# Block-sparse attention with a gated feed-forward: a finish of seven quarter products, routing moved into it, and sums over up to four units

### What is the reference?

```python
# x: [2, 2048, 1024] fp32; 32 query heads of 32, 8 key heads; blocks of 64
xn = layernorm(x)
q, k, v = split(xn @ w_qkv.T + b_qkv); q, k = rope(q), rope(k)
probs = softmax(where(causal & (16 local blocks | every 8th key block), q @ k.T / 32, min))
s = (probs @ v) @ w_dense.T + b_dense                    # "dense", 1024 x 1024
H = xn @ W.T + b                                         # "gate", 1024 x 1024
z = xn @ A                                               # rank 32
H_slice = H[:, 1::2, :8];  d_slice = z[:, 1::2] @ LiMEs.T
logits = 0.5 * H_slice / max|H_slice| + 0.5 * d_slice / max|d_slice|   # maxima over all tokens
p = softmax(logits); w = p * sigmoid((p - second largest p) / 0.5); w /= sum(w)
delta = (z * (repeat(w, 2) @ LiMEs)) @ Bmat * 0.5
out = x + s * silu(H + delta)
```

### What was edited?

- `finish` goes over the output in groups of 512 tokens, and each half of a group (128 rows of the upper and 128 of the lower half, 1024 columns) is made of seven products of quarter size instead of eight (Winograd's form of Strassen's method). VectorE forms four sums of the inputs and the low halves, ScalarE the high halves; six combinations of products are made on VectorE. All dense results are written to HBM first; then all gates are computed, and dense results and x are loaded back for the end of the sum.
- The sums of the weights are formed in `project` by GpSimd, and 56 pieces are split there where there were 32. x transposed and the context go to HBM as fp32, no longer as two halves.
- `route` is gone as a stage: its steps stand between the products of `finish`.
- Up to four units of probabilities are added for one sum (GROUP), GpSimd does one multiplication for a context where it did two and a subtraction, and the order of instructions in attention is made anew from the changed constants.

```diff
-GROUP = 3
+GROUP = 4
 OUTW = 512
-GATE_LEAD = 3
+HT = TG // 2
+KU = KC // 2
+PARTS = 7
 ...
-COPY_OUT, TURN_DVE, SPLIT_POOL, PLACING = 540.0, 700.0, 3800.0, 4000.0
+COPY_OUT, TURN_DVE, SPLIT_POOL, PLACING = 540.0, 700.0, 1300.0, 4000.0
 ...
+                        made = SUMS0 + step_of(r, s) * 4
+                        if f == 2:
+                            pool.wait_ge(out_loaded, 32 * step_of(r, s) + 32)
+                            nc.gpsimd.tensor_tensor(sums[:, 0, :], quarters[:, 0, 1, :], quarters[:, 0, 0, :],
+                                                    ALU.subtract).then_inc(sums_done, 1)
 ...
-            route(nc, limes, stages, both, ident32, pair_odd, zstack, load_group, banks)
 ...
-                nc.gpsimd.tensor_tensor(c_hi[k][:, :], context[k][:, :], total[k][:, :], ALU.mult)
-                nc.gpsimd.tensor_tensor(scaled[:, :], context[k][:, :], total[k][:, :], ALU.mult).then_inc(scaled_done, 1)
-                pool.wait_ge(scaled_done, n)
-                nc.gpsimd.tensor_tensor(c_lo[k][:, :], scaled[:, :], c_hi[k][:, :],
-                                        ALU.subtract).then_inc(c_lo_done, 1)
+                nc.gpsimd.tensor_tensor(scaled[k][:, :], context[k][:, :], total[k][:, :], ALU.mult).then_inc(scaled_done, 1)
 ...
+    A11, A12, A22, S1, S2, S3, S4 = range(PARTS)
+    W11, W21, W22, T4, T1, T2, T3 = range(PARTS)
+    PRODUCTS = ((S1, T1), (S3, T3), (A11, W11), (S2, T2), (A12, W21), (A22, T4), (S4, W22))
 ...
+            def load_ins(q, half):
+                n = 2 * (q - QUADS) + half
+                if n == 0:
+                    for i in range(TILES):
+                        sp.wait_ge(stored[i], 16 * QUADS)
+                    sp.wait_ge(low_done, STEPS)
+                    sp.wait_ge(hi_copied, 2 * STEPS)
+                    sp.wait_ge(result_done, TILES * QUADS)
+                if n >= INS:
+                    before = QUADS + (n - INS) // 2
+                    sp.wait_ge(result_done, TILES * before + (4 if (n - INS) % 2 == 0 else 3))
+                sp.dma_start(dense_in[n % INS], d_v[row_tile(q, half)]).then_inc(in_loaded[n % INS], 16)
+                sp.dma_start(xres[n % INS], x_v[row_tile(q, half)]).then_inc(in_loaded[n % INS], 16)
 ...
+            for q in range(2 * QUADS):
+                more = q // 2 + 1 < 2 * STEPS
+                g, k = q // 2 + 1, 2 * (q % 2)
+                scale = SCALES[is_gate(q)]
+                if more:
+                    high(g, k)
+                if is_gate(q - 1):
+                    gate(q - 1, C12)
+                if q:
+                    store(q - 1, C22)
+                    store(q - 1, C21)
+                act.wait_ge(multiplied, products(q, 1))
+                if q:
+                    act.wait_ge(combined, 6 * (q - 1) + E_AT)
+                nc.scalar.activation(s5[:, :], SB5[q % 2][:, :], ACT.Copy, scale=scale).then_inc(copied, 1)
+                if more:
+                    high_sums(g, k)
+                    high(g, k + 1)
+                if q:
+                    store(q - 1, C12)
+                act.wait_ge(multiplied, products(q, 3))
+                if q:
+                    act.wait_ge(combined, 6 * (q - 1) + U_AT)
+                nc.scalar.activation(s1[:, :], SB1[:, :], ACT.Copy, scale=scale).then_inc(copied, 1)
 ...
+            def add_up(g, k):
+                n = g * KU + k
+                a11, a21 = raw[n % RAWS][:, 0, 0:HT], raw[n % RAWS][:, 0, HT:TG]
+                a12, a22 = raw[n % RAWS][:, 1, 0:HT], raw[n % RAWS][:, 1, HT:TG]
+                to = sums[n % SUMS]
+                dve.wait_ge(raw_loaded[n % RAWS], 16 * (n // RAWS + 1))
+                nc.vector.tensor_tensor(to[:, 0, :], a21, a22, ALU.add).then_inc(sums_done, 1)
+                nc.vector.tensor_tensor(to[:, 2, :], a11, a21, ALU.subtract).then_inc(sums_done, 1)
+                dve.wait_ge(sums_done, 4 * n + 1)
+                nc.vector.tensor_tensor(to[:, 1, :], to[:, 0, :], a11, ALU.subtract).then_inc(sums_done, 1)
+                dve.wait_ge(sums_done, 4 * n + 3)
+                nc.vector.tensor_tensor(to[:, 3, :], a12, to[:, 1, :], ALU.subtract).then_inc(sums_done, 1)
 ...
+                if more:
+                    add_up(g, k)
+                if is_gate(q - 1):
+                    gated(q - 1, 2, C21)
+                if more:
+                    low(g, k)
+                dve.wait_ge(multiplied, products(q, 2))
+                dve.wait_ge(copied, 2 * q + 1)
+                combine(p57, SB7, scale, s5)
+                if more:
+                    add_up(g, k + 1)
+                if is_gate(q - 1):
+                    gated(q - 1, 3, C12)
+                dve.wait_ge(multiplied, products(q, 3))
+                dve.wait_ge(copied, 2 * q + 2)
+                dve.wait_ge(combined, 6 * q + E_AT)
+                combine(p157, SB1, scale, p57)
+                if more:
+                    low(g, k + 1)
+                dve.wait_ge(multiplied, products(q, 4))
+                combine(p16, SB6, scale, s1)
 ...
+            def multiply(q, n, bank, start, weights_at, last):
+                g, at = q // 2, q % 2
+                m, w = PRODUCTS[n]
+                for k in range(KU):
+                    for j, (part, half) in enumerate(((0, 0), (0, 1), (1, 0))):
+                        mm = nc.tensor.matmul(bank[:, :], mats[g % 2][part][:, k, m, at * P:(at + 1) * P],
+                                              weights_at[:, k, half, :], start=(start and k == 0 and j == 0),
+                                              stop=(last and k == KU - 1 and j == 2), skip_group_check=True)
+                return mm
 ...
+                    if n == 0 and q >= 2:
+                        pe.wait_ge(combined, 6 * (q - 2) + C12_AT)
+                    if n == 1 and q:
+                        pe.wait_ge(combined, 6 * (q - 1) + C21_AT)
+                    if n == 2 and q:
+                        pe.wait_ge(first_out, q)
+                    if n == 3 and q:
+                        pe.wait_ge(combined, 6 * (q - 1) + C22_AT)
+                    if n == 4:
+                        if i is not None:
+                            mix(i)
+                        pe.wait_ge(copied, 2 * q + 2)
+                        pe.wait_ge(combined, 6 * q + F_AT)
+                    if n == 5:
+                        pe.wait_ge(combined, 6 * q + E_AT)
+                    mm = multiply(q, n, bank, n < 4, weights_at, n in (3, 4, 5, 6) and not gate)
+                    if gate and n >= 4:
+                        mm = adapt(q, *((0, 0), (1, 0), (0, 1))[n - 4], bank)
+                    mm.then_inc(multiplied, 1)
+                    if gate and n == 4:
+                        pe.wait_ge(combined, 6 * q + U_AT)
+                        adapt(q, 1, 1, SB6).then_inc(adapted, 1)
 ...
```

More of the change, by code:

```diff
@@ L438, in mk_recurrent_d1 @@
[L438 to L453, removed]
+        project(nc, x, w1, b_qk, b_v, rope, consts, limes_t, adapter_out, b_ffn, w_out, q_parts, k_parts, xt_parts,
+                v_parts, w_parts, z_parts, ident32, ident_bf, pair_odd, mask_q, mask_k, mask_early, mask_late,
+                both, bstack, banks)
@@ L564, in project @@
         Z_AT, DELTA_AT = 8, 11
+        Z_STORE = 6
         def following(r, s):
@@ L1667, in finish @@
-        gate_full = sem("gate_full")
-        dense_full = sem("dense_full")
+        raw = [sb(f"quarters{i}", [P, 2, TG], F32) for i in range(RAWS)]
+        sums = [sb(f"sums{i}", [P, 4, HT], F32) for i in range(SUMS)]
+        mats = [[sb(f"mats{i}_{part}", [P, KU, PARTS, HT], F16) for part in range(2)] for i in range(2)]
+        w_spare = sb("w_spare", [P, KU, 2, OUTW], F16)
+        s5 = sb("s5", [P, OUTW], F32)
+        s1 = sb("s1", [P, OUTW], F32)
+        p57 = sb("p57", [P, OUTW], F32)
@@ new lines, in finish @@
+        u, logits, work, probs, equal, weights = small[0:6]
+        rows = [small[6][:, i * NTOK:(i + 1) * NTOK] for i in range(8)]
+        m1, m2, ties = rows[0:3]
+        lim, tops, top_all, half_inv = small[7][0:E, 0:RANK], small[7][:, 32:34], small[7][:, 34:36], small[7][:, 36:38]
+        bias = shared[:, 2, :]
+        z_in = [shared[0:RANK, 3, i * TG:(i + 1) * TG] for i in range(2)]
+        zp = [shared[0:RANK, 4, i * TG:(i + 1) * TG] for i in range(2)]
+        w_t = shared[0:E, 5, 0:TG]
@@ new lines, in by_token @@
+        def by_token(t):
+            return t.rearrange("p (t e) -> p t e", e=E)
+        ROUTEB = banks[0:3]
+        SB5 = banks[3:5]
+        SB7, SB1, SB6 = banks[5], banks[6], banks[7]
+        raw_loaded = [sem(f"raw_loaded{i}") for i in range(RAWS)]
+        sums_done = sem("sums_done")
+        hi_done = sem("hi_done")
+        lo_done = sem("lo_done")
+        w_loaded = [sem(f"gate_w_loaded{i}") for i in range(PARTS)]
+        multiplied = sem("multiplied")
+        adapted = sem("adapted")
@@ new lines, in finish @@
+        bias_loaded = sem("bias_loaded")
+        lim_loaded = sem("lim_loaded")
```

(203 more changed lines are left out.)

628 lines of the change are left out of this document (292 added, 336 removed).

### What does the profiler show before the change?

How to read it: one execution, slowest core, us unless ns; L and a number is a source line. 1 busy time by engine, 2 the same in 40 slices (tenths; PEclk the granted TensorE clock), 3 DMA queues, 4 the chain that set the end, 5 groups by cost and what they waited for, 6 DMA issues and landing times. The chain is left out here.

```text
span 3074.8 us, 65582 instructions
## 1 busy us (share of the span) xinstructions
PE 2919.7 (95%) x21567; PEld 1384.3 (45%) x21567; DVE 1755.4 (57%) x3009; ACT 1285.4 (42%) x2886; POOL 1595.9 (52%) x682
## 2 busy tenths in 40 slices
PE   5999999868999999999999999999999999999999
PEld 3555555423444444444444444444444444444444
DVE  6767767666767766766767677677666011111111
ACT  3222222225656666656666566666566000000000
POOL 1222222206878878878878788788788111111111
PEclk9999999959999999999999999999999999999999
DMA  8333332324201220222022112211220522221400
GB/s 261 131 130 131 131 132 101 108 30 119 42 19 31 41 45 7 43 42 41 12 42 41 27 23 41 45 17 33 42 41 12 215 106 108 107 106 62 152 25 31
DMA packets 137257, 221.06 MB, mean 72 GB/s; under 512 B 15041, under 2 KB 97089, under 8 KB 132738
## 3 DMA queue, kind: packets, MB, share of 16 engines
q1 hardware_dynamic: 123138, 183.69, 22.8%
q10 hardware_dynamic: 13824, 33.56, 3.0%
HBM read 131.46 MB, written 85.46 MB: 71 GB/s over the span
## 5 line engine op out<-in xcount | busy, mean ns | idle before, releaser
L1434 DVE TENSOR_REDUCE partial<-bank 128x1 f32<-128x512 f32 (+4 forms) x1817 | 1103.2, 662 | 434.2 <-PE bank L1529 432.0
L1397 ACT ACTIVATE probs<-bank 128x512 f32<-128x512 f32 (+6 forms) x2368 | 992.4, 489 | 570.2 <-PE bank L1550 555.4
L1354 POOL TENSOR_TENSOR added<-probs 128x2048 f32<-128x2048 f32 (+1 forms) x192 | 644.5, 3357 | 271.9 <-ACT probs L1397 141.9
L1550 PE MATMUL bank<-q_stack,k_stack 97*128 97x512 f16 (+6 forms) x2368 | 695.5, 329 | 24.2 <-issue 22.7
L1529 PE MATMUL bank<-k_stack,q_stack 96*128 96x512 f16 (+4 forms) x2633 | 651.6, 316 | 8.8 <-POOL k_stack L1317 7.5
L1358 POOL TENSOR_TENSOR added<-added,probs 128x2048 f32<-128x2048 f32 (+1 forms) x144 | 495.6, 3442 | 14.8 <-ACT probs L1397 7.3
L1561 PE MATMUL bank<-probs,v_slot 128*32 128x512 f32 (+6 forms) x4736 | 480.9, 489 | 9.4 <-issue 6.4
L1728 POOL TENSOR_TENSOR result<-gated,xres 128x512 f32<-128x512 f32 x64 | 81.0, 1265 | 604.7 <-DVE gated L1774 604.7
L1767 DVE SCALAR_TENSOR_TENSOR dense<-bank,bias 128x512 f32<-128x512 f32 x64 | 44.3, 692 | 596.6 <-PE bank L1808 596.6
L688 POOL TENSOR_TENSOR rotated<-by_cos,by_sin 128x512 f32<-128x512 f32 x80 | 136.7, 1709 | 461.9 <-DVE by_sin L906 461.9
L1550 PEld LDWEIGHTS bank<-q_stack,k_stack 97*128 97x128 f16 x2368 | 225.0, 98 | 308.2 <-ACT probs L1397 105.5
(11 more groups left out here) (139 smaller groups left out, 2939.8 us busy)
## 6 DMA issues: line engine op xcount, KB each, us to landing
q_stack<-q_parts SPq DMA_DIRECT2D x102, 256.0 KB, 9.4
xin<-x ACTq DMA_DIRECT2D x32, 512.0 KB, 7.1
ct<-ctx_parts SPq DMA_DIRECT2D x16, 1024.0 KB, 11.6
xres<-x SPq DMA_DIRECT2D x8, 2048.0 KB, 15.2
out<-result ACTq DMA_DIRECT2D x64, 256.0 KB, 2.1
xt_parts<-xt_hi SPq DMA_DIRECT2D x8, 1024.0 KB, 7.3
xt_parts<-xt_lo SPq DMA_DIRECT2D x8, 1024.0 KB, 10.2
out_raw<-w_out SPq DMA_DIRECT2D x32, 256.0 KB, 2.6
```

The source lines that it names most:

```text
L1354: nc.gpsimd.tensor_tensor(dst, of(members[0]), of(m), ALU.add).then_inc(units_added, 1)
L1397: nc.scalar.activation(probs[PROB_SLOT[unit]][:, h, 0:BLK * n], SCOREB[SCORE_SLOT[k]][:, 0:BLK * n], ACT.Exp, scale=SM_SCALE).then_inc(pro ...
L1434: nc.vector.tensor_reduce(dst, src, AX.X, ALU.max).then_inc(max_read, 1)
L1550: last = nc.tensor.matmul(o, a, b, start=(m == 0), stop=(m == len(mms) - 1), skip_group_check=True)
```

### What were the times without the change?

| what | value |
|---|---|
| time, median of 3 runs | 3077.69 us (3077.1 to 3079.48) |
| the profiled execution's own time, and its span | 3076.93 us, 3074.8 us |
| PE busy over the span | 2919.7 us (95%) |
| DVE, ACT, POOL busy | 1755.4, 1285.4, 1595.9 us |
| mean granted TensorE clock | 0.974 |
| first finish matmul; end of span | 2389.95 us; 3074.8 us |

### Did it help?

The kernel now needs 1.5% less time.

The changed kernel takes 3032.01 us (median of 4 runs, 3031.39 to 3032.93) against 3077.39 us: a ratio of 0.9853 (95% interval 0.9839 to 0.9868), 45.4 us less. The profiled execution's span is 3029.6 us where it was 3074.8 us.

| stretch | before, us | after, us | difference |
|---|---|---|---|
| start to the last matmul of the projection | 602.8 | 620.9 | +18.1 |
| from there to attention's first matmul | 58.4 | 33.7 | -24.7 |
| attention, first to last matmul | 1719.1 | 1662.0 | -57.1 |
| from there to the first quarter product (before: gate product) | 9.7 | 26.3 | +16.7 |
| from there to the end | 684.9 | 686.7 | +1.8 |

What follows compares the result with a forecast made beforehand. TensorE was taken to bound three stages, doing nothing useful between projection and attention. Summed by stage, 3078 - 25 (gap) + 2 (projection) - 15 (attention) + 7 (finish) gave about 3046 us, between 3006 and 3074 in eight cases of ten.

Steps and rivals of the forecast that it cites:

- Attention: In attention: sums over four units need about 896 fewer columns per head in each of 16 groups, minus 15 us.
- GpSimd's relief: In attention: GpSimd also does less in all; no size of its own was given.
- The gap: Between projection and attention: routing's stage goes, the load of the first q and k stays, minus 25 us.
- The projection: In projection: more splitting beside a nearly full TensorE, about 2 us more.
- The finish: In finish: fewer matmuls save 83 us, 83 us are given back, plus 7 us with what queues add.
- Its main wait: In finish's gate half: C12's store ahead of S1's copy makes the copy about 3.5 us late, 14 times, 49 us.
- The later start: At finish's start: the first matmul waits for inputs to be loaded, summed and split, about 20 us more.
- The other side: Gate half takes 27 us a half-group instead of 22, attention's new order gains nothing: 3120 us; chance of slower 0.12.

### Why was the prediction right on the time and wrong on three of its terms?

The time was forecast at 3046 us, between 3006 and 3074, and measured at 3032. That it came so close is in part luck: attention gave 42 us more than forecast, and the projection and the finish took back 16 and 11.5 us more.

**The main cause.** The kernel became faster because attention became 57 us shorter (1719.1 to 1662.0 us) and the idle stretch for routing ahead of it 25 us shorter; the projection and the finish gave back 18 us each. Of attention's 57 us, 47 lie in its eight loops of two groups each (210.0 to 204.1 us a loop). Two parts of the change act there: GpSimd's smaller work for a context (one operation instead of three, and one fp32 store instead of two), and sums over four units with the order of instructions that is made from the changed constant for GpSimd's work. With the first part alone, the sums over three units and the old order kept, the loop took 205.9 us: 8 x 4.1 = 32 us. The second part took the rest, 8 x 1.8 = 14 us, and it needs the first: in the kernel before, with GpSimd's three operations, four units and the new order made the kernel 66 us slower, and the new order alone 54 us. With four units and the new order in both, three operations instead of one took the loop from 204.1 to 218.2 us, and TensorE's waits for the sums that GpSimd adds from 12.3 to 95.3 us.

The cause of about half of the 32 us stays open. About 2.0 us of the 4.1 lie at two waits of TensorE for sums that GpSimd adds right behind its three operations for a context. Another 1.9 us lie at one stop of 0.7 to 1.0 us in each loop, in the middle of a group of matmuls, for which the profile shows no cause; the kernel before alone has it. Operation and store were not tried apart, nor four units with the old order and one operation. Of the 10 us of attention beyond eight equal loops, 7.9 are one wait for GpSimd's first sum, near 718 us; of the six kernels measured for this, the three with three operations have it (7.6 to 9.0 us), the three with one have none. These three also differ in what is loaded then, so its cause is not settled.

**Attention, forecast 15 us less, measured 57.** Two steps failed. The forecast counted fewer columns of sums alone, seven matmuls of 512 columns a group, at the price of a record in the profile (94.4 us for 712); but a matmul of these shows as two records. A sum of 512 columns over four heads makes eight, and in the trace it takes about 1 us, twice what was put down. With that the sums alone would have been 30 us, and with all else as in the changed kernel, three units instead of four cost 26 us in the loops. The larger miss was to grant GpSimd's relief nothing ("GpSimd also does less in all"), although TensorE waited 28.9 us for its sums on the page before. GpSimd's busy share would not have told it: it was 170.5 us of a loop of 209.4 us, and it is 168.2 of 204.4 in the changed kernel, since the larger sums fill what the context leaves. What counts is which of its operations stand ahead of a sum that TensorE wants next.

**The gap, forecast 25 us less, measured 24.7.** The load of the first q and k was forecast to stay and to set the end of the gap, and it does; TensorE waits 33.7 us from its last projection matmul to attention's first.

**The projection, forecast 2 us more, measured 18.** It was costed as more work beside a full TensorE. The work fits; the order of it doesn't. In the first 512 tokens ScalarE waits 6.8 us for the first fp32 store of x transposed to land, and the first projection matmul comes at 44.5 us instead of 35.8. TensorE's wait for `natural_z`, which VectorE copies out of a bank, grew from 7.0 to 13.9 us, at the starts of two loops of the projection where VectorE shows idle time with nothing that the profile names as its end. With two buffers more for the first stores the projection ended 3.7 us earlier, and the total showed no gain (3034.26 us), so these costs are read from the trace and not shown by a run.

**The finish, forecast 7 us more, measured 18.5.** The forecast let the fewer matmuls save 83 us and gave as much back. Its main wait was right to the count: 14 waits, at most 3.5 us, 45.3 us in all, where 14 of 3.5 us were forecast. ScalarE's store of one finished quarter of the half-group before (C12) waits for VectorE and GpSimd, and it stands ahead of the copy (S1) that TensorE needs for its next product. With that store moved behind the copy the kernel took 2989.98 us, a half-group of the gate half fell from 23.9 to 20.3 us, and 42 us came free. What the sum missed is that TensorE runs at the lower clock (0.50) behind 13 of these 14 waits: the twelve matmuls behind one took 4.16 us and, with the store moved, 2.75 us, about 1.4 us 13 times, 18 us. The later start (20 us forecast) was 16.7 us.

**The other side.** The forecast's way to 3120 us, a half-group of 27 us in the gate half under its loads of dense results and x, did not come: it took 23.9 us. All transfers together, these loads among them, moved 169 GB/s there, and TensorE waited for none of them.

### What carries over to other kernels?

An engine that feeds the bounding engine deserves a term of its own in the sum, read from what the bounding engine waits behind and not from a busy share: with the same matmuls in the same order, two operations more on GpSimd for each context turned the gain from larger sums into a loss (204.1 to 218.2 us a loop). A constant by which a program orders its instructions should be tried by itself when the work that it stands for changes: alone it cost 54 us, and with GpSimd's smaller work and sums over three units it still cost 1.5 us a loop (205.9 to 207.4). Before a finish with fewer matmuls is credited, follow each in-order engine through one period: a store that waits for another engine, ahead of the copy that frees a bank, cost 42 us, half of what the fewer matmuls were to save, and nearly each wait of about 3 us cost almost half as much again in clock.

### What did the runs show of the hardware?

- TensorE's granted clock fell with idle times of 3.25 to 3.53 us, in 13 of 13 cases in the gate half of the changed kernel: the slice from 2807 to 2810 us reads 0.53, that from 2811 on 1.00. Behind the one wait of 2.56 us it reads 1.00 (2664.7 to 2668 us), and so it does with waits of 0.57 us in the kernel with the store moved (2692.2 to 2985 us).
- VectorE's low half of 128 x 512 took 1.76 us where GpSimd's addition of the result ran at the same time (both at about 2820 us of the changed kernel), and 0.68 us otherwise. The Trainium skill, "SBUF — State Buffer", section "Who interferes with whom", says that a VectorE instruction with two inputs in SBUF contends with a GpSimd instruction that reads SBUF; this trace agrees, 1.76 against 0.68 us.
- A change of the instruction order alone, with the same matmuls, moved the loop of attention from 210.0 to 216.9 us when GpSimd had three operations for a context, and from 205.9 to 207.4 us with one.
